# Summing every other state of the third token block on ScalarE and GpSimd, with roots, softplus sums and the second norm rearranged

**Trace summary.** How to read it: one execution, slowest core, us unless ns; L and a number is a source line. 1 busy time by engine, 2 the same in 40 slices (tenths; PEclk the granted TensorE clock), 3 DMA queues, 4 the chain that set the end, 5 groups by cost and what they waited for, 6 DMA issues and landing times. The chain is left out here.

```text
span 4960.2 us, 53068 instructions
## 1 busy us (share of the span) xinstructions
PE 3927.5 (79%) x15856; PEld 2262.9 (46%) x15856; DVE 4186.3 (84%) x5319; ACT 2716.1 (55%) x3905; POOL 3493.3 (70%) x2791
## 2 busy tenths in 40 slices
PE   8777568787788877787778877888777877878788
PEld 4444444454444444444444544444444444444444
DVE  2689989898889988899898988989988998989810
ACT  2566565665556655565556555566556656565500
POOL 0487788777787777777787767867777777879700
PEclk9877779998989989899898989999899998989889
DMA  4333234454444444454354544445444544544354
GB/s 170 119 112 100 85 115 152 132 162 130 156 145 151 154 127 139 136 179 141 121 167 127 163 127 152 154 134 160 138 138 141 178 137 130 165 135 149 119 160 130
DMA packets 366876, 698.48 MB, mean 141 GB/s; under 512 B 32061, under 2 KB 138685, under 8 KB 366462
## 3 DMA queue, kind: packets, MB, share of 16 engines
q1 hardware_dynamic: 224894, 430.53, 26.7%
q10 hardware_dynamic: 140160, 260.36, 17.0%
q0 software_dynamic: 1536, 4.20, 0.3%
HBM read 568.87 MB, written 126.09 MB: 140 GB/s over the span
## 5 line engine op out<-in xcount | busy, mean ns | idle before, releaser
L534 POOL TENSOR_TENSOR dBx<-u_sb,b_row 128x512 f32<-128x512 f32 x2048 | 2591.0, 1286 | 570.9 <-DVE h_sb L1099 529.1
L1099 DVE TENSOR_TENSOR_SCAN h_sb<-dA_ps,dBx 128x512 f32<-128x512 f32 x2048 | 2452.2, 1213 | 228.8 <-ACT dA_ps L1393 200.2
L1393 ACT ACTIVATE dA_ps<-dt_sb,a_sb 128x512 f32<-128x512 f32 x2048 | 1399.0, 688 | 1264.3 <-DVE h_sb L1099 1244.9
L607 PE MATMUL hT_ps<-ident,h_sb 128*128 128x128 f32 x8192 | 1400.2, 301 | 818.1 <-DVE h_sb L1099 522.5
L607 PEld LDWEIGHTS hT_ps<-ident,h_sb 128*128 128x128 f32 x8192 | 1059.2, 155 | 1865.1 <-DVE h_sb L1099 823.5
L908 DVE SCALAR_TENSOR_TENSOR y_acc<-hT_ps,c_now,y_acc 128x512 f32<-128x512 f32 x1472 | 1078.0, 732 | 128.1 <-PE hT_ps L607 119.9
L657 PE MATMUL f_ps<-w_ring,y_ring 128*128 128x512 f32 x2048 | 1077.5, 619 | 0.0
L519 POOL TENSOR_TENSOR y_acc<-y_acc,y_part 128x512 f32<-128x512 f32 x448 | 574.4, 1282 | 416.0 <-ACT y_part L1238 399.0
L693 PE MATMUL f_ps<-w_ring,h2nT 128*128 128x512 f32 x1024 | 540.2, 620 | 26.6 <-DVE res L983 26.6
L755 PE MATMUL m_ps<-lowT,m_ring 128*128 128x512 f32 x704 | 379.8, 666 | 74.1 <-DVE cz L996 55.9
L657 PEld LDWEIGHTS f_ps<-w_ring,y_ring 128*128 128x128 f32 x2048 | 334.8, 200 | 61.1 <-issue 61.1
(11 more groups left out here) (144 smaller groups left out, 2987.0 us busy)
## 6 DMA issues: line engine op xcount, KB each, us to landing
b_row<-b_rows ACTq DMA_DIRECT2D x512, 256.0 KB, 3.5
w_ring<-w_o SPq DMA_DIRECT2D x256, 512.0 KB, 3.9
y_ring<-y_spill SPq DMA_DIRECT2D x256, 256.0 KB, 4.2
w_ring<-w_f SPq DMA_DIRECT2D x128, 512.0 KB, 3.9
m_ring<-m_in SPq DMA_DIRECT2D x256, 128.0 KB, 3.6
xc_spill<-cz ACTq DMA_DIRECT2D x64, 512.0 KB, 3.1
u_sb<-xc_spill SPq DMA_DIRECT2D x32, 1024.0 KB, 8.0
silu_z_spill<-z_st ACTq DMA_DIRECT2D x64, 512.0 KB, 3.1
```

Of the source, the lines that this page charges most:

```text
L534: nc.gpsimd.tensor_tensor(dBx[:, i, :], u_sb[:, g % 2, i, :], b_row[:, s % 4, :], ALU.mult) \
L607: mm = nc.tensor.transpose(hT_ps[:, tb % 2, i * P:(i + 1) * P], h_sb[:, s % 2, i, tb * P:(tb + 1) * P], ident[:, :])
L1099: nc.vector.tensor_tensor_scan(h_sb[:, s % 2, i, :], dA_ps[:, i % 2, :], dBx[:, i, :], 0.0, ALU.mult, ALU.add).then_inc(scan_done, 1)
L1393: nc.scalar.activation(dA_ps[:, i % 2, :], dt_sb[:, g % 2, i, :], ACT.Exp, scale=a_sb[:, 4 * g + i, n:n + 1]).then_inc(exp_done, 1)
```

**Old kernel.**

- median of 3 runs: 4962.88 us (4954.53 to 4964.98)
- profiled execution, its time: 4962.03 us
- its span in the profile: 4960.2 us
- VectorE (DVE) busy: 4186.3 us, 84%
- TensorE (PE) busy: 3927.5 us, 79%
- GpSimd (POOL) busy: 3493.3 us, 70%
- ScalarE (ACT) busy: 2716.1 us, 55%
- mean granted TensorE clock: 0.899 of full speed

**Task.**

```python
h = embed(ids)                                   # [8, 512, 1024]
x, z = split(layernorm(h) @ in_proj_w)           # 2048 channels each
xc = silu(conv4(x) + conv_b)
dt_r, Bm, Cm = (rmsnorm(part) * w for part in split(xc @ x_proj_w.T, (64, 16, 16)))
dt = softplus(dt_r @ dt_proj_w.T + dt_bias)
# for each state n of 16 and each channel d, along time t:
h_n[t] = exp(dt[t] * A[d, n]) * h_n[t - 1] + dt[t] * Bm[t, n] * xc[t]
ys[t] = sum_n h_n[t] * Cm[t, n]
h = h + ((ys + D * xc) * silu(z)) @ out_proj_w.T
x2 = layernorm(h)                                # "the second norm"
h = h + x2 @ W.T + b + routed_low_rank(x2)       # one of four ranks a token, by softmax scores
```

**Patch.**

- Of block 2, even states (0, 2, ..., 14 of a group) are scaled by ScalarE and added by GpSimd, as block 3 is; odd ones stay on VectorE. `y_part` has a buffer for each of the two blocks. GpSimd adds block 2 ahead of the third input of a step and block 3 ahead of the fourth.
- The inverse roots of the three norms were 14 small VectorE operations each (a bit trick and three Newton steps). Now ScalarE takes exp(-0.5 ln v) and GpSimd does one Newton step.
- Softplus: dt_bias comes in through one more row of the matmul; ScalarE works from PSUM, and VectorE adds max(raw, 0) from PSUM. Before, ScalarE copied raw to SBUF first. ScalarE takes the logarithm tile by tile, not two at a time.
- The second norm is folded: rows are turned un-normed, the weights' column sums take out the mean (two more rows of `bt_sb`, made in the first batch), and 1/deviation is put on as VectorE adds the dense result.
- Slots of several z tiles, softplus tiles and others move.

```diff
+def by_vector(S, tb):
+    return tb < 2 or S % 16 == 15 or (tb == 2 and S % 2 == 1)
-def by_vector(S, tb):
-    return tb < TB - 1 or S % 16 == 15
...
-            def add_part(S):
+            def add_part(S, tb):
...
-                        if i == 3:
-                            add_part(S - 2)
+                        if i >= 2:
+                            add_part(S - 2, i)
                         ge(pool, scan_done, 4 * (S - 1) + i + 1)
                         nc.gpsimd.tensor_tensor(dBx[:, i, :], u_sb[:, g % 2, i, :], b_row[:, s % 4, :], ALU.mult) \
...
-                    if i == 1 and 0 <= S - 2 < NB * STEPS and not by_vector(S - 2, TB - 1):
-                        scale_part(S - 2)
+                    if i < 2 and 0 <= S - 2 < NB * STEPS and not by_vector(S - 2, i + 2):
+                        scale_part(S - 2, i + 2)
...
-                    nc.vector.scalar_tensor_tensor(out=raw, in0=raw, scalar=0.0, in1=sp_tmp[:, k, :],
+                nc.vector.scalar_tensor_tensor(out=dt_sb[:, gn % 2, i, :], in0=bank[:, :], scalar=0.0, in1=sp_tmp[:, i % 2, :],
...
-                nc.scalar.activation(h_row[:, tb, :], res[:, tb, :], ACT.Identity, scale=rstd2[:, tb:tb + 1],
-                                     bias=shift2[:, tb:tb + 1]).then_inc(h2n_done, 1)
+                nc.scalar.activation(lnv2[:, :], mv2[:, :, 1], ACT.Ln, bias=eps_sb[:, 0:1]).then_inc(root_chain, 1)
...
+                nc.scalar.activation(rstd2[:, :], lnv2[:, :], ACT.Exp, scale=-0.5).then_inc(rstd2_near, 1)
...
+            def closer(y, v, tmp):
...
+                then(nc.gpsimd.tensor_tensor(tmp, v, y, ALU.mult))
+                then(nc.gpsimd.tensor_tensor(tmp, tmp, y, ALU.mult))
+                then(nc.gpsimd.tensor_scalar(tmp, tmp, -0.5, 1.5, ALU.mult, ALU.add))
+                return nc.gpsimd.tensor_tensor(y, y, tmp, ALU.mult)
...
-                    ins = nc.vector.tensor_tensor(res[:, tb, half * L:(half + 1) * L], res[:, tb, half * L:(half + 1) * L],
-                                                  f_ps[:, tb, :], ALU.add)
+                    ins = nc.vector.scalar_tensor_tensor(out=res[:, tb, half * L:(half + 1) * L], in0=f_ps[:, tb, :],
+                                                         scalar=rstd2[:, tb:tb + 1], in1=res[:, tb, half * L:(half + 1) * L],
+                                                         op0=ALU.mult, op1=ALU.add)
```

More of the change, by code:

```diff
@@ L32 @@
           for tp, h in HALVES for half in range(2) for kp in range(-1, 8) for m in range(4)}
-T_SLOT = {4 * (h + 20) + j: (tp, j) for tp, h in HALVES for j in range(4)}
-FL_SLOT = {4 * (h + 21) + m: (tp, m) for tp, h in HALVES for m in range(4)}
+T_SLOT = {4 * (h + 19) + j: (tp, j) for tp, h in HALVES for j in range(4)}
+FL_SLOT = {4 * (h + 21) + 1 + m: (tp, m) for tp, h in HALVES for m in range(4)}
 W_SLOT = {4 * (h + 22) + 18 * half + 4 * k + m: (tp, half, k, m)
           for tp, h in HALVES for half in range(2) for k in range(4) for m in range(4)}
-RT_SLOT = {4 * (h + 24): tp for tp, h in HALVES}
+RT_SLOT = {4 * (h + 24) + 1: tp for tp, h in HALVES}
@@ L45 @@
           248: 0, 249: 1, 252: 2, 253: 3}
-D_AT = ((8, 9, 10, 11), (8, 9, 10, 11), (9, 10, 11, 12), (8, 9, 10, 11))
-D_SLOT = {4 * (16 * g + n) + 2: (g, i) for g in range(4) for i, n in enumerate(D_AT[g])}
+D_AT = ((28, 29, 33, 34), (93, 97, 101, 105), (166, 170, 174, 178), (214, 215, 218, 219))
+D_SLOT = {slot: (g, i) for g in range(4) for i, slot in enumerate(D_AT[g])}
 FOLD_SLOT = {24 * (c - 5) + m: (c, m) for c in (5, 6, 7) for m in range(16)}
+SUMS_SLOT = {72 + 16 * half + m: (half, m) for half in range(2) for m in range(8)}
@@ L49 @@
+AG_SLOT = 104
 GATHER_AT = 40
 A_O = {4 * h + (40, 78)[half]: (tp, half) for tp, h in HALVES for half in range(2)}
[L52 to L56, removed]
+A_T = {slot + 6: tpj for slot, tpj in T_SLOT.items()}
+A_RS = {4 * (h + 21) + 2: tp for tp, h in HALVES}
@@ L57 @@
+A_FL = {4 * (h + 23) + 2: tp for tp, h in HALVES}
+A_EXP = {4 * (h + 24) + 1: tp for tp, h in HALVES}
+A_XM = {4 * (h + 25) + 3: tp for tp, h in HALVES}
 A_OUT = {4 * (h + 32): tp for tp, h in HALVES}
 A_Z = {(slot + 6) % SLOTS: tile for slot, tile in Z_SLOT.items()}
-A_ZS = {47: 2, 88: 3, 95: 4, 103: 5, 212: 6, 219: 7, 1: 0, 6: 1}
+A_ZS = {3: 0, 67: 1, 78: 2, 82: 3, 99: 4, 131: 5, 223: 6, 233: 7}
 A_TAP = {4 * (27 + c) + 1: c for c in range(16)}
 A_SILU = {4 * (29 + 2 * q) + 2: q for q in range(8)}
-A_SP = {slot + 7: gi for slot, gi in D_SLOT.items()}
@@ L63 @@
-A_LN = {slot + 9: gi for slot, gi in D_SLOT.items() if gi[1] % 2}
+A_SP = {slot + 5: gi for slot, gi in D_SLOT.items()}
 V_S = {4 * h + (42, 80)[half]: (tp, half) for tp, h in HALVES for half in range(2)}
 V_M = {4 * (h + 20) + 1: tp for tp, h in HALVES}
-V_SC = {4 * (h + 23) + 1: tp for tp, h in HALVES}
-V_CH = {4 * (h + 23) + 3: tp for tp, h in HALVES}
+V_SC = {4 * (h + 23) + 3: tp for tp, h in HALVES}
+V_CH = {4 * (h + 24) + 3: tp for tp, h in HALVES}
 V_ADD = {4 * h + (109, 126)[half]: (tp, half) for tp, h in HALVES for half in range(2)}
@@ L70 @@
 V_CONV = A_TAP
-V_SUM = {slot + 10: gi for slot, gi in D_SLOT.items() if gi[1] % 2}
-V_E2, V_NORM = 14, 4 * 45
+V_SUM = {slot + 7: gi for slot, gi in D_SLOT.items()}
+V_E2, V_NORM, A_NORM, V_SCALE = 16, 4 * 45, 4 * 45 + 2, 4 * 47
+P_E2, P_NORM = V_E2 + 5, A_NORM + 4
+P_RS = {slot + 4: tp for slot, tp in A_RS.items()}
 def dt_in_x(g, i):
     return g == 1 or (g in (0, 3) and i % 2 == 1)
+def by_vector(S, tb):
+    return tb < 2 or S % 16 == 15 or (tb == 2 and S % 2 == 1)
 def stt_count(S, tb):
-    return 49 * (S // 16) + 3 * (S % 16) + tb
@@ L87, in scaled_count @@
[L87 to L94, removed]
-def by_vector(S, tb):
-    return tb < TB - 1 or S % 16 == 15
+    in_group = sum(by_vector(n, k) for n in range(16) for k in range(TB))
+    return in_group * (S // 16) + sum(by_vector(n, k) for n in range(S % 16) for k in range(TB)) + sum(by_vector(S, k) for k in range(tb))
+def scaled_count(S, tb):
+    return sum(not by_vector(n, tb) for n in range(16)) * (S // 16) + sum(not by_vector(n, tb) for n in range(S % 16))
@@ L102, in ge, with pool_count @@
+def pool_count(S, tb):
+    return scaled_count(S, tb) - (S // 16) - (S % 16 > 0)
 def ge(eng, sem, value):
@@ L133, in fills @@
             rows += [(slot, bank, (kind, b + 1)) for kind, slot in (("E1", E1_SLOT), ("E3", E3_SLOT)) for bank in "mx"]
-            rows += [(E2_SLOT[k], bank, ("E2", b + 1)) for k, bank in enumerate("mx")]
+            rows += [(E2_SLOT[2 * k], bank, ("E2", b + 1)) for k, bank in enumerate("mx")]
             rows += [(slot, "m", ("X", b + 1, c)) for slot, c in X_SLOT.items()]
@@ L153, in orders @@
 def orders(nb):
[L155 to L170, removed]
+    rows = [("mx", (kind, 0)) for kind in ("E1", "E2", "E3")]
+    rows += [("x", ("XP", 0)), ("m", ("B", 0))]
+    rows += [("mx"[dt_in_x(3, i)], ("D", 0, i)) for i in range(GT)]
+    rows += [("mx"[tile % 2], ("Z", 0, tile)) for tile in range(4)]
+    place = {("X", 0, c): c for c in range(16)}
+    place.update({("Z", 0, tile): 16 + tile for tile in range(4)})
     for b in range(nb + 1):
-        for slot, bank, key in It(b, nb).fills():
-            order[bank][key] = len(order[bank])
+        rows += [(bank, key) for slot, bank, key in It(b, nb).fills()]
         for slot, kind, batch, tile in It(b, nb).tiles():
             place[kind, batch, tile] = len(place)
-    return order["m"], order["x"], place
+    emptied, dt_before, last = {"m": {}, "x": {}}, {"m": {}, "x": {}}, {"m": None, "x": None}
+    count = {"m": 0, "x": 0}
+    for banks, key in rows:
+        for bank in banks:
+            emptied[bank][key] = count[bank]
+            if last[bank] is not None and last[bank][0] == "D":
+                dt_before[bank][key] = GT * last[bank][1] + last[bank][2] + 1
+            last[bank] = key
+            if key[0] != "D":
+                count[bank] += 1
+    return emptied["m"], emptied["x"], dt_before["m"], dt_before["x"], place
 F_O, F_T, F_W = 0, 2, 6
@@ L273, in build @@
         rstd2 = sb("rstd2", [P, HB])
-        shift2 = sb("shift2", [P, HB])
-        rms = sb("rms", [P, 6, TB])
-        rtmp = sb("rtmp", [P, 3 * TB])
+        lnv2 = sb("lnv2", [P, HB])
+        rms = sb("rms", [P, 3, TB])
+        rms_sum = sb("rms_sum", [P, 3, TB])
+        root1 = sb("root1", [P, 2, TB])
+        root2 = sb("root2", [P, 2, HB])
+        root3 = sb("root3", [P, 2, 3, TB])
         route = sb("route", [P, 3, HB, NR])
@@ L306, in build @@
         z_stored = [sem(f"z_stored{j}") for j in range(2)]
+        part_scaled = {tb: sem(f"part_scaled{tb}") for tb in (2, 3)}
+        part_added = {tb: sem(f"part_added{tb}") for tb in (2, 3)}
         low_loaded = [sem(f"low_loaded{j}") for j in range(TB)]
[L308 to L311, removed]
+        xcg_loaded, szg_loaded, dtw_loaded, idx_loaded, lowb_loaded, wf_loaded, bt_loaded = (
+            sem(n) for n in ("xcg_loaded", "szg_loaded", "dtw_loaded", "idx_loaded", "lowb_loaded", "wf_loaded", "bt_loaded"))
```

(154 more changed lines are left out.)

309 lines of the change are left out of this document (162 added, 147 removed).

**Predicted.** The prediction took VectorE to bound the scan, with GpSimd and TensorE nearly level after the change. From 4963 us it took 330 off, gave 90 back and took 30 off: about 4690 us, 4580 to 4820 in 8 of 10 cases.

**Outcome.** New time over old: 0.9661, so faster.

| | before | after |
|---|---|---|
| median | 4963.73 us (4 runs) | 4793.11 us (4 runs, 4788.77 to 4798.37) |
| ratio | 1 | 0.9661, 95% interval 0.9644 to 0.9677 |
| span in the profile | 4960.2 us | 4786.6 us |
| VectorE busy | 4186.3 us | 3941.4 us |
| GpSimd busy | 3493.3 us | 3752.4 us |

The account below looks back on a forecast made before the run.

Parts of the forecast that it names:

- What bounds the scan: In the scan, VectorE was said to bound: busy 525.4 of a 582.4 us window, TensorE 467.8, GpSimd 439.2.
- Softplus sums: On VectorE, 128 softplus sums were to fall from 1249 ns to about 732 by reading PSUM, 66 us.
- Roots: On VectorE, 32 inverse roots of 14 small operations at about 170 ns were to go, 76 us.
- Block 2: VectorE loses 256 block sums, 187 us; GpSimd gains 224 additions, 287 us; some 90 us given back in waits.
- The way to the other side: GpSimd's waits for ScalarE's parts, 399 us, double and hold the scans; with 400 us on their path, near 5060 us.
- The chain at the second norm: The stretch where all engines dip, by the second norm, loses part of its chain and gives some 30 us.
- Setup: The setup was to add a few us.

**Why the prediction was right in direction and range, and where a step failed.**

**The main cause.** The kernel gained because the softplus sums became shorter and the inverse roots left VectorE, and a ScalarE copy went with the former. With the move of block 2 taken back the kernel took 4770.1 us against 4963.0 before. With the softplus sums undone on top it took 4881.9, with the roots undone 4861.0, with both 4970.4. So the two parts are the whole gain, 200 us, and the move of block 2, which gives the change its name, costs 23 (4793.1 against 4770.1). TensorE's granted clock rose as well, from 0.90 to 0.92 over the scans, but little of the gain can have come that way: VectorE's scans and block sums waited 140 us for TensorE's transposes before and 130 with the move taken back.

**What bounds the scan.** The prediction said VectorE. As long as block 2 stayed on VectorE the runs agree: with the roots put back, VectorE was busy 94 us longer over the scans, its idle time stayed (363 and 361 us), and the stretch grew by 93. With the move of block 2 it is no longer so: VectorE was busy 110 us less and idle 127 us more.

**Softplus sums.** Said: from 1249 to about 732 ns, 66 us. Measured: 679 ns, and VectorE's busy time for them fell from 154.9 to 86.9 us. As time the part is worth 112 us: the copies of raw values that left ScalarE had stood ahead of decays, and with copies and sums put back scans waited 54 us more for decays (165.1 to 219.0). The copies alone were not put back, so their share is read from these waits. The term was mis-sized: the prediction named ScalarE's lost copies, but gave them no time. Nor is the gain on VectorE a price of reading SBUF as such. The shortest sum with both operands in SBUF took 0.68 us too (shortest, median and longest ns in the kernel before):

```profile
L942 DVE SCALAR_TENSOR_TENSOR dt_sb<-dt_sb,sp_tmp x128: 677/852/3276, 167.9 to 4569.2; 128x512 f32<-128x512 f32 x128
```

The 29 sums that began while GpSimd was idle took at most 0.69 us; the 99 that began while it was at work took 1.41 in the mean. With one operand in PSUM all 128 took 0.66 to 0.69 us, whatever GpSimd did: what the change took away is the time for which GpSimd held them.

**Roots.** Said: 32 roots of 14 operations at 170 ns, 76 us. Measured: 91 us with the roots put back, all of it VectorE's busy time. The mechanism held, and the term was some 15 us too small. In the trace of before, operations of a root start 0.20 us after each other, though most are busy for 0.16 to 0.17, and in 12 of the 32 roots the first one took 1.19, ending as GpSimd's operation beside it ended.

**Block 2: the step that failed.** Said: VectorE loses 187 us, and about 90 are given back because GpSimd becomes level with it. Measured: everything is given back and 23 us more, 210 in place of 90. The sizes of the work were right (the additions went from 574 to 857 us, a sum takes 730 ns), and waits between the two engines did come up; their price was wrong. The runs show some of it:

- GpSimd's time. With its new additions cut to an eighth of their columns, which leaves out seven eighths of those partial sums, the kernel took 4706.1 us, 87 less, for 214 us less of additions. Of VectorE's own time 24 us went with them, as the squares of the next item fell back to 1.01 us. The move had raised the scans' waits for GpSimd's inputs from 7.5 to 96.9 us.
- VectorE's operations on SBUF operands stood behind a busy GpSimd. The squares of the projection's norm took 1.00 us in the mean with block 2 on VectorE and 4.01 after the move (8.0 and 32.1 us in all). The scalings of that norm were held too, but not by the move: 47.6 us with block 2 on VectorE, 47.2 after, 5.6 in the kernel before.
- Even with the narrow additions the move would have been worth 64 us, not 187. Scans' waits for decays rose from 165.1 to 207.1 us with the move, and ScalarE had 256 more scalings of 674 ns (173 us) in the order with the decays. That these scalings delay the decays is argued from the order, not tested; how the rest divides is open.

The way to the other side that the prediction feared, GpSimd's waits for ScalarE's parts doubling from 399 us, did not come: they were 330.7 us after the change.

**The chain at the second norm.** Said: the fold gives some 30 us. Measured: with only the fold and the moved slots left, the kernel took 4970.4 us against 4965.7 before (ratio 1.0002 to 1.0025), so together they brought nothing. This zero is a sum. The part behind the last scan became 24 us shorter (251 to 227), the setup 13 longer (184 to 197), and the stretch of the scans 18 longer (4525 to 4543). In that stretch the scaling of the projection's norm, which had stood right behind its roots while GpSimd waited, now stood two steps later beside a busy GpSimd, and took 38.4 us in place of 5.6. In the stretch where all engines dipped VectorE's idle time was mostly scans that waited for decays, and over the whole kernel these waits did not shrink (200.2 to 207.0 us). What the fold alone would bring was not run.

**Setup.** Said: a few us more. Measured: 17 us more ahead of the first scan, and 25 us less behind the last.

The sum, 4690, was 103 us too low, inside the range of 4580 to 4820. About 120 of the miss is block 2 (97 gained as forecast, 23 lost), and 30 the fold; the softplus sums and roots, some 60 us better than forecast, hide part of it. Without these 60 us the time would have been some 4850, above the range: that the range held was luck.

**What to carry to other kernels.**

Before moving work from a full engine to an idle one, count what the second engine does per step, not over the span: GpSimd, busy 70% of the span, had six operations of 1.28 us to do in some steps, and the engine it relieved then waited for it. Such a count tells that waits will come, not how much: here 90 us were set aside for them, and 210 came back. Take away first what frees two engines at once: reading PSUM directly took a copy from ScalarE and took VectorE's sums out of GpSimd's way (1249 to 679 ns). Look at an operation's shortest and longest time, not only its mean: a wide spread says that something holds it. When a change has parts, time the kernel without the part that names it.

**What the runs showed of the hardware.**

A small VectorE operation with two SBUF inputs can be held for as long as GpSimd runs back to back: up to 5.34 us for squares that take 0.56 in the setup, where GpSimd does nothing, and 6.95 us for one scaling that otherwise takes 0.43. The same work with one operand in PSUM, in more and smaller operations, took 0.2 to 0.4 us each beside the same GpSimd and made the kernel 46 us faster (4793.1 to 4746.9). Operations with one SBUF input were held as well, in the timelines up to the end of GpSimd's work beside them: the copy of C's 64 columns took up to 1.65 us after the change (0.19 where it was not held), and the first operation of a second norm's root, in the kernel before, 1.19 (0.17). The Trainium skill, page "SBUF — State Buffer", section "Who interferes with whom", states that a VectorE instruction with two SBUF inputs contends with a GpSimd instruction that reads SBUF. The Trainium skill, page "SBUF — State Buffer", section "Summary: rules for kernel authors", states that the second one to issue blocks until the first finishes. The trace agrees that VectorE's operation is held; here the hold lasted over several GpSimd operations in a row, not one.
